# Second graph pass as products of a bf16 table of edge counts with h2 in three bf16 parts

## The diff under test

The path for edges that come sorted and not too uneven no longer ranks edges by src or scatters records. A table `count_d` in DRAM (row: dst node, column: src node, bf16, rows 8192 entries apart, 6272 of them used) holds how often each pair occurs. During the first pass ScalarE's queue clears it, 1.6 MB a turn, VectorE compares each edge with its 39 neighbours on either side to count equal pairs, and GpSimd scatters the counts, 128 entries of 2 bytes each, 782 scatters in place of 800 (301 during the pass, 481 behind it, and 7 staged ones between). ScalarE and VectorE split each tile of h2 into three bf16 parts in SBUF. The second pass takes 7 groups of 7 tiles of src; in each, 49 blocks of the table (128 rows by 896 columns) are loaded, and each 128 x 128 piece is the weights of two bf16 products: one of 512 columns (high and middle part of h2) and one of 256 (low part), summed over the 49 blocks in 7 banks. At the end of a group VectorE adds the two halves of each bank into X. The schedule of the second pass (ahead of the node tiles) and the gathers remain only on the path for other inputs.

```diff
-                    scatter_src(sidx[:, j:j + 1], srec[:, j, :], s_scat[h])
+                        if h == 0:
+                            eng.wait_ge(s_blank, (u - 2) * 16)
+                            standing(eng, apart_pool)
+                    scatter_count(sidx[:, j:j + 1], smany[:, j:j + 1], s_scat[h])
...
+            def fill_blank(j):
+                eng.wait_ge(s_blank, j * 16)
+                eng.dma_start(count_d[bass.ds(j * P, P), 0:BLOCKS * P].rearrange("p (k n) -> p k n", k=4),
+                              blank.bitcast(BF16).unsqueeze(1).to_broadcast([P, 4, BLOCKS * P // 4])).then_inc(s_blank, 16)
...
+                if j == 1:
+                    eng.wait_ge(s_fill, done + 1)
+                    around = bass.AP(pair.tensor, pair.offset + 1, [pair.ap[0], [1, 2 * NEAR - 1], [1, CUT]])
+                    eng.tensor_tensor(equal, around, own.unsqueeze(1).to_broadcast([P, 2 * NEAR - 1, CUT]),
+                                      ALU.is_equal).then_inc(s_fill, 1)
...
+                    eng.activation(flat(H3[0]), bank[4 + a][:, 0:H], ACT.Copy, scale=rs[:, bass.ds(t, 1)])
                     eng.activation(ob[:, a, :], bank[4 + a][:, 0:H], ACT.Copy,
                                    scale=rs[:, bass.ds(t, 1)]).then_inc(p2["out"], 1)
+                if "mid" in do:
...
+                    eng.activation(H3[1][:, bass.ds(t, 1), :].rearrange("p a n -> p (a n)"), rest1[:, a, :],
+                                   ACT.Copy).then_inc(p2["mid"], 1)
...
+                    def load_counts(g, k, u):
+                        lo, hi = GROUPS[g]
+                        j, n = u * LSET + k, BLOCKS * g + u * LSET + k
+                        wait(eng, e2["agg"], n - LSET + 1)
+                        eng.dma_start(Ab[:, (k + BLOCKS * g) % LSET, 0:(hi - lo) * P],
+                                      count_d[bass.ds(j * P, P), lo * P:hi * P]).then_inc(s_in2[(k + BLOCKS * g) % LSET], 16)
...
+                        eng.wait_ge(s_in2[a], v * 16 + 16)
+                        for i in range(hi - lo):
+                            if begin and g:
+                                eng.wait_ge(e2["add"], (GROUPS[g - 1][0] + i + 1) * 2)
+                            eng.matmul(bank[i][:, :].rearrange("p (k n) -> p k n", k=2), Ab[:, a, i * P:(i + 1) * P],
+                                       H2[:, :, bass.ds(j, 1), :].rearrange("p k a n -> p k (a n)"), start=begin, stop=False)
+                            ins = eng.matmul(bank[i][:, H:2 * H], Ab[:, a, i * P:(i + 1) * P],
+                                             H3[2][:, bass.ds(j, 1), :].rearrange("p a n -> p (a n)"),
+                                             start=False, stop=last)
+                        ins.then_inc(e2["agg"], 1)
...
-            schedule(chain, 1, 2)
-
-            def blocks_of_supertiles():
...
+                            for half in range(2):
+                                wait(eng, e2["add"], (lo + i) * 2 + half)
+                                eng.scalar_tensor_tensor(v, bank[i][:, half * H:(half + 1) * H], rs[:, lo + i:lo + i + 1], v,
+                                                         ALU.mult, ALU.add).then_inc(e2["add"], 1)
```

More of the change, by code:

```diff
@@ L54 @@
 EARLY = 7
-BURST = 10
 NSET = 4
@@ L60 @@
 EARLY_COUNTS = 10
+SHIFT = 13
+LINE = 1 << SHIFT
+NEAR = 40
+CUT = 23
+SLACK = 100.0
+GROUPS = tuple((7 * g, 7 * g + 7) for g in range(7))
 def wait(eng, sem, value):
@@ L114, in gnn_ffn_kernel @@
     DCOL = COLS // PAIRS
[L116 to L119, removed]
+    MOVE_FROM, MOVE_TO = 5, (NT - LSET) // LSET
     MOVED = MOVE_TO - MOVE_FROM
     HEAD = EARLY * (MOVED + 1)
-    FRONT = EARLY * (MIDDLE_TURNS + 2 - MOVE_FROM + 1)
-    assert ORDER_TURNS <= MOVE_TO and 2 * (HEAD - FRONT) <= COLS and 6 * FRONT <= COLS and 2 * BURST == 4 * (LSET - 3)
+    CUTS = -(-E // (P * CUT))
+    SCATTERS = CUTS * CUT
+    SPAN = CUT + 2 * NEAR
+    BLOCKS = GROUPS[-1][1]
+    assert BLOCKS * P >= N and N < LINE - 65 and P * CUT % 64 == 0 and CUTS + 2 < MOVE_TO and HEAD < SCATTERS
     half_of = lambda h: 4 if h == 0 else EARLY - 4
@@ L159, in gnn_ffn_kernel @@
         pos_src = col(10592, I32)
[L160 to L167, removed]
+        blank = R[:, 3200:3984]
+        near = R[:, 4400:4400 + CUTS * SPAN].bitcast(I32).rearrange("p (m n) -> p m n", n=SPAN)
+        many_all = R[:, 8192:8192 + SCATTERS // 2].bitcast(BF16)
+        equal = R[:, 8600:8600 + (2 * NEAR - 1) * CUT].rearrange("p (d c) -> p d c", c=CUT)
+        node_of, far_off = R[:, 10420:10420 + SPAN].bitcast(I32), R[:, 10525:10525 + CUT + NEAR]
+        cell_all = R[:, 10592:10592 + SCATTERS].bitcast(I32)
+        over, pair = R[:, 12592:12592 + CUT + NEAR], R[:, 12660:12660 + SPAN].bitcast(I32)
+        ahead_of = R[0:1, 8800:8800 + NT]
+        sooner, later, aside, change = (R[:, 7904 + 24 * k:7904 + 24 * k + CUT] for k in range(4))
+        aside, change = aside.bitcast(I32), change.bitcast(I32)
+        edge_i = R[0:1, 7604:7604 + 2 * NEAR + SCATTERS * P - E].bitcast(I32)
+        H3 = [XT[:, k, :].bitcast(BF16)[:, 0:NPAD * 2].rearrange("p (t n) -> p t n", n=H) for k in range(2)]
+        H2 = XT[:, :, :].bitcast(BF16)[:, :, 0:NPAD * 2].rearrange("p k (t n) -> p k t n", n=H)
+        H3.append(R[:, 0:NPAD].bitcast(BF16).rearrange("p (t n) -> p t n", n=H))
+        Ab = W[:, 0:LSET * 832].bitcast(BF16).rearrange("p (a n) -> p a n", a=LSET)
+        rest1 = W[:, 4096:5120].rearrange("p (a n) -> p a n", a=NSET)
         src_lo, src_hi = col(11392), col(12192, BF16, COLS // 2)
@@ L249, in gnn_ffn_kernel @@
         sidx = sb("sidx", [P, CHUNK], I32)
+        smany = sb("smany", [P, 8], BF16)
+        spare_i = sb("spare_i", [P, CUT], I32)
         srec = sb("srec", [P, CHUNK, 3], I32)
@@ L470, in load1 @@
                        .then_inc(s_ldr[a], 16)
-                steps(eng, load1, ("load", 0), count=count, ahead=LSET, before=stage_begin,
-                      fills=((MOVE_FROM, MIDDLE_TURNS + 2, stage_next, lambda: eng.wait_ge(s_srcpos, 2)),
-                             (MIDDLE_TURNS + 2, MOVE_TO, stage_next, None)))
+                steps(eng, load1, ("load", 0), count=count, ahead=LSET,
+                      fills=((0, 1, pairs_around, None), (1, MOVE_FROM, None, stage_begin),
+                             *((a, b, lambda j, u, ready=ready: stage_next(j, u, ready), None)
+                               for a, b, ready in ((MOVE_FROM, 13, 3), (13, 40, 11), (40, MOVE_TO, 14)))) if narrow else ())
             either(eng, 0, loads1)
@@ L633, in _, with counts_left @@
-            for h in range(2):
-                eng.wait_ge(s_scat[h], sent[h])
+            staged = 32 * (MOVED + 1)
+            def counts_left():
+                eng.wait_ge(s_blank, 16 * BLOCKS)
+                for c in range(EARLY):
+                    h = c // 4
+                    if c % 4 == 0:
+                        eng.wait_ge(s_staged[h], staged)
+                    scatter_count(sidx[:, c:c + 1], smany[:, c:c + 1], s_scat[h])
+                eng.wait_ge(s_many, CUTS)
+                for c in range(HEAD, SCATTERS):
+                    h = (c - HEAD) // CHUNK % 2
+                    if (c - HEAD) % CHUNK == 0:
+                        eng.wait_ge(s_scat[h], sent[h])
+                    scatter_count(cell_all[:, c:c + 1], many_all[:, c:c + 1], s_scat[h])
+                    sent[h] += 16
+                for h in range(2):
+                    eng.wait_ge(s_scat[h], sent[h])
@@ L635, in _, with scatter_src @@
+            counted = eng.value_load(flag_i[0:1, 1:2], min_val=0, max_val=1)
+            with eng.If(counted > 0):
+                counts_left()
+            with eng.Else():
+                eng.sem_inc(s_staged[0], staged)
             eng.sem_inc(s_order, 1)
             phase_end(eng, 5)
-            def gathers2(count, narrow):
-                steps(eng, lambda k, u, do: gather(k, u, erec, s_rec2, e2["agg"], 1, h2, s_g2), ("gather", 0),
+            def scatter_src():
+                eng.wait_ge(s_places, 2)
+                with eng.Fori(0, COLS // CHUNK) as t:
+                    eng.tensor_copy(sidx[0:ROWS, :], pos_src[:, bass.ds(t * CHUNK, CHUNK)]).then_inc(s_staged[0], 1)
+                    eng.tensor_copy(srec[0:ROWS, :, :], rec[:, bass.ds(t * CHUNK, CHUNK), :]).then_inc(s_staged[0], 1)
+                    eng.wait_ge(s_staged[0], t * 2 + (staged + 2))
+                    standing(eng, apart_pool)
+                    for c in range(CHUNK):
+                        where = bass.IndirectOffsetOnAxis(ap=sidx[0:ROWS, c:c + 1], axis=0)
+                        eng.indirect_dma_start(out=rec_s[:, :], out_offset=where, in_=srec[0:ROWS, c, :],
+                                               in_offset=None).then_inc(s_back, 16)
+                    eng.wait_ge(s_back, t * (16 * CHUNK) + 16 * CHUNK)
@@ L756, in step1, with blank_next, functions1 @@
                                    ACT.Copy).then_inc(e1["cT"], 1)
```

(145 more changed lines are left out.)

296 lines of the change are left out of this document (128 added, 168 removed).

## The computation

```python
# x: (6250, 256) f32; src, dst: (100000,), sorted by dst; edge_attr_50: (100000, 50)
x = x + L0_gnn(layernorm(x), edge_index, edge_weight, edge_attr_50, ...)   # first graph pass
x = x + L0_ffn(layernorm(x), ...)                                          # top half of the nodes
x = x + L1_gnn(layernorm(x), W, edge_index)                                # second graph pass
x = x + L1_ffn(layernorm(x), ...)                                          # two of eight experts

def L1_gnn(x, W, edge_index):                    # loops (n, n) are added to the edges
    deg = segment_sum(ones, src, N)
    h = x @ W.T
    msgs = (rsqrt(deg)[src] * rsqrt(deg)[dst])[:, None] * h[dst]
    return segment_sum(msgs, src, N)
```

## The kernel as it stood

| what | us |
|---|---|
| median of 3 runs (3769.53 to 3772.09) | 3770.18 |
| the profiled execution | 3773.85 |
| its span | 3772.2 |
| PE busy | 3278.8 (87%) |
| DVE busy | 2473.6 (66%) |
| POOL busy | 2396.4 (64%) |
| ACT busy | 1579.6 (42%) |
| mean DMA rate | 70 GB/s |

### Its profile

How to read it: one execution, slowest core, us unless ns; L and a number is a source line. 1 busy time by engine, 2 the same in 40 slices (tenths; PEclk the granted TensorE clock), 3 DMA queues, 4 the chain that set the end, 5 groups by cost and what they waited for, 6 DMA issues and landing times. The chain is left out here.

```text
span 3772.2 us, 77714 instructions
## 1 busy us (share of the span) xinstructions
PE 3278.8 (87%) x18548; PEld 2787.5 (74%) x18548; DVE 2473.6 (66%) x6708; ACT 1579.6 (42%) x3670; POOL 2396.4 (64%) x2440
## 2 busy tenths in 40 slices
PE   5899999999999999985799976777777777729997
PEld 3799999999999999973588854555555555518886
DVE  6699998888888877777322245666666666652444
ACT  6566666666666666635688842000000000023232
POOL 1356777777777777667777776777777777740000
PEclk9999999999999999996899988999999999969999
DMA  5333333333333333301000013333333333300000
GB/s 148 85 84 83 84 84 84 85 84 85 85 85 84 84 86 85 83 10 28 2 1 1 1 32 88 105 105 105 105 105 105 105 105 106 106 19 16 17 19 29
DMA packets 331444, 265.16 MB, mean 70 GB/s; under 512 B 250311, under 2 KB 280068, under 8 KB 331259
## 3 DMA queue, kind: packets, MB, share of 16 engines
q0 software_dynamic: 100816, 207.58, 19.6%
q1 hardware_dynamic: 225172, 52.63, 7.0%
q10 hardware_dynamic: 5396, 4.32, 0.4%
HBM read 241.68 MB, written 21.99 MB: 70 GB/s over the span
## 5 line engine op out<-in xcount | busy, mean ns | idle before, releaser
L594 POOL DMA_INDIRECT W<-h,erec x1564 | 1518.7, 971 | 673.8 <-issue 396.6
L1082 PE MATMUL bank<-W 128*128 128x256 f32 x3128 | 779.7, 392 | 231.5 <-DMA W<-h,erec 228.9
L1082 PEld LDWEIGHTS bank<-W 128*128 128x128 f32 x3128 | 564.2, 190 | 447.0 <-issue 353.5
L949 PE MATMUL bank<-m_sb,W 128*128 128x256 f32 x3128 | 738.1, 379 | 0.0
L949 PEld LDWEIGHTS bank<-m_sb,W 128*128 128x128 f32 x3128 | 593.5, 190 | 76.9
L599 POOL DMA_INDIRECT rec_s<-R x506 | 522.7, 1033 | 154.2 <-issue 154.2
L1656 DVE SCALAR_TENSOR_TENSOR X<-bank,rs,X 128x256 f32 x782 | 342.3, 479 | 360.2 <-PE bank L1082 359.8
L690 ACT ACTIVATE st<-st (+5 forms) x13 | 2.9, 220 | 1087.7 <-DVEq L1218 1087.6
L743 ACT ACTIVATE W<-bank 128x512 f32<-128x512 f32 x391 | 233.5, 597 | 525.2 <-PE bank L949 522.5
L960 PEld LDWEIGHTS bank<-W 128*128 128x128 f32 x3128 | 410.4, 192 | 21.6 <-DVE W L1358 1.5
L936 PE MATMUL bank<-W,m1e 101*128 101x128 f32 x3128 | 415.0, 276 | 0.0
(11 more groups left out here) (299 smaller groups left out, 3923.1 us busy)
## 6 DMA issues: line engine op xcount, KB each, us to landing
W<-h,erec POOLq DMA_INDIRECT x1564
attr<-in_edge_attr SPq DMA_DIRECT2D x390, 50.0 KB, 1.8
h<-W SPq DMA_DIRECT2D x100, 128.0 KB, 1.7
rec_s<-R POOLq DMA_INDIRECT x506, 2.1
erec<-rec_d SPq DMA_DIRECT2D x391, 3.0 KB
erec<-rec_s SPq DMA_DIRECT2D x391, 3.0 KB, 1.8
out_x<-W SPq DMA_DIRECT2D x24, 256.0 KB, 2.1
rec_s<-srec,sidx POOLq DMA_INDIRECT x294, 2.2
```

The source lines that it names most:

```text
L594: eng.indirect_dma_start(out=Gt[:, a % GSET, g, :], out_offset=None, in_=table[:, :], in_offset=where).then_inc(s_out[a % GSET], 16)
L949: ins = eng.matmul(bank[4 + b][:, g * H:(g + 1) * H], S1[:, b, k, g * P:(g + 1) * P], m2_sb[:, k, :], start=False, stop=(k == 1 and g == G ...
L1082: ins = eng.matmul(bank[b][:, j * H:(j + 1) * H], hot, Gt[:, a % GSET, g, :], start=(g == 0), stop=(g == GRP - 1))
```

## Measured

The kernel now needs 45.8% more time.

The changed kernel took 5496.19 us (5495.52 to 5498.29, 4 runs) against 3769.86 us before in the same comparison: 1.4579 times as long, 95% interval 1.4553 to 1.4604. Its profiled execution has a span of 5494.3 us.

A forecast was written before the change was run, and what follows sets the result against it. GpSimd's indirect gathers were taken to bound the second pass. Its 173 us gain and 25 us saved between the passes, from 3770, gave about 3572 us, predicted between 3530 and 3650.

The forecast's parts named there:

- the change removes all gathers of the second pass: Second pass: GpSimd's 782 indirect gathers, 1.26 us apart, bound it and all go, replaced by 2401 pairs of bf16 products.
- The strongest way to a slower end: Second pass: table rows 16 KB apart load at only 60 GB/s; pass 1310 us, kernel near 4075; any slower end 0.05.
- The pair of bf16 products: Second pass on TensorE: 512 columns at 0.22 us plus half that for 256, 0.32 to 0.33 us a pair.
- 0.03 us a load: Second pass: bf16 weight loads, from 24.2 us for 800, should hide under the products.
- 810 were forecast: Second pass: whole length about 810 us, with TensorE's products about 775 us and table loads 750 us just under TensorE.
- hide the clearing and counting within 10 us: First pass: bound by TensorE, it should absorb clearing and counting within 10 us either way.
- 25 us shorter: Between the passes: fewer scatters save 33 us, h2 splitting adds perhaps 20, the schedule goes; 25 us counted as saved.
- 25 scatters fewer: Behind the first pass: 25 fewer scatters at 1.34 us each, 33 us; the scatters were taken to set the second pass's start.
- 173 were forecast: Second pass: gain of 173 us, from 983 us down to about 810.
- the 5 forecast: Second pass: at six changes of group TensorE waits for 14 additions of 0.48 us each, some 5 us net.
- the 775 us: Second pass: TensorE's time for 2401 pairs of bf16 products at 0.32 to 0.33 us a pair.

## Looking back

### Why the prediction was wrong

**The main cause.** The forecast was 3572 us, 198 us faster; the changed kernel took 5496, 1726 us slower. The reason is that its table was never read. A made-up pair in front of the first edge carries dst node 0, as the first edge does; the test for nodes with more than 40 edges takes the two, 40 places apart, for one long node, and the whole second pass goes to the branch for other inputs. With the made-up pairs moved to nodes from 100 on, one constant and nothing else, the kernel took 3631.93 us, 1864 us less. With the other condition, that the edges stay within 100 nodes of an even spread, made impossible to fail, it still took 5495.87.

**The step that failed** is the sentence that the change removes all gathers of the second pass. It took for granted that the branch with the table runs, since the branch before it did. The forecast priced the new branch and never asked what a new condition does on these inputs. The strongest way to a slower end that it named, loads of the table at 60 GB/s and 4075 us, was a rival inside the wrong branch: with the table in use the loads brought 95 GB/s and TensorE waited for them once, 7.2 us ahead of the first product.

**Where the 1726 us are.** The branch taken has lost what hid its work. Scattering the records by src ran beside the first pass and the FFN before; now VectorE ranks the edges while GpSimd waits 254 us, and then GpSimd scatters 800 times from 2565 to 3900 us with nothing beside it. The second pass starts 1589.5 us later for that, and takes 440 supertiles in place of 391, at 2.55 us each, which makes up most of the 133 us that remain. Building the table, 782 scatters, is paid for and thrown away. TensorE's granted clock was 0.50 during the scattering and 0.60 in this second pass, 1.2 GHz for most of it, but it waits for gathers there, as before.

**What was right, with the table in use.** The pair of bf16 products was put at 0.32 to 0.33 us; TensorE's timeline has the first products of two successive pairs 0.32 to 0.33 us apart:

```profile
3159.32 0.38 PE L1193 MATMUL bank<-XT,W 128*128 128x512 bf16 x1
3159.54 0.27 PE L1195 MATMUL bank<-R,W 128*128 128x256 bf16 x1
3159.64 0.38 PE L1193 MATMUL bank<-XT,W 128*128 128x512 bf16 x1
3159.86 0.27 PE L1195 MATMUL bank<-R,W 128*128 128x256 bf16 x1
3159.97 0.38 PE L1193 MATMUL bank<-XT,W 128*128 128x512 bf16 x1
```

The weight loads, 99 ns each in the records, hide under them, but with little to spare beside a product of 256 columns: the forecast's 0.03 us a load was the busy time of 800 loads that overlap one another, and a single one of those takes 96 ns. The Trainium skill, in "TensorE: Matmul & The Clock Gate" under "Step-by-step: what each phase is for", says that TensorE pulls a weight load ahead of products in flight; the trace agrees: each load begins while the product before it runs (one of 0.10 us at 2400.36, with a product of 256 columns, 0.11 ahead of its own), with 0.22 us from a product of 512 columns to the next product and 0.11 us from one of 256. The second pass took 832 us (2335.9 to the end of the last addition at 3167.7) where 810 were forecast and 989 were needed before.

**Terms that were mis-sized.** Three, 56 us together by the traces: with the table in use the kernel gained 142 us on the one before, and the forecast was 198.

1. (33 us) The first pass was to hide the clearing and counting within 10 us; it grew by 33. Counting on VectorE, with two sums of 2.29 us and a comparison of 2.05 us in each of 34 turns of eight supertiles, makes one supertile in eight 0.8 us longer, 28 us in all; the rest is at the beginning of the pass. Making the comparison twice added 71 us (34 x 2.05 is 70). Clearing a second table added 23, while the counting ran and at the beginning, so the first table's clearing may have a share in the 33 that no run separates. The forecast looked at TensorE's busy time and not at the time by which VectorE may be late. The Trainium skill, in "VectorE: DVE Perf Modes" under "Rules for kernel authors", calls tensor_reduce, the operation of these sums, the slowest of that engine. Of these sums the trace agrees, 897 summed elements a partition took 2.29 us and 1817 compared ones 2.05 us, but that is their transposed view: sums over neighbouring elements took about half of that per element (the figures are below).

2. (7 us) The stage between the passes was to be 25 us shorter and is 18 shorter: 689 us from the last product of the first pass (1647.0) to the first of the second (2335.9), where the kernel before has 707 (1613.7 to 2320.3). The reason given, 25 scatters fewer, is only a part of it. At 1.34 us each those 25 would by estimate have put the last scatter near 2343; it starts at 2309 us, while the node tiles' last products end at 2329, so the scatters no longer set the start, and the node tiles do. The stretch ahead of the node tiles, where the second pass's schedule was dropped, is 18 us shorter (601 us from the last product of the first pass to the first node tile, before 619), TensorE's wait behind the tiles went from 23 to 7 us, and splitting h2 took 16 back: the 50 tiles last 81 us in place of 64. The first node tile before, then the first and the last with the table in use, and the first product on the table:

```profile
2233.04 1.54 PE L906 MATMUL bank<-ident,W 128*128 128x128 f32 x6 [4.78 <-DVE W L1230]
...
2248.02 1.51 PE L1019 MATMUL bank<-ident,W 128*128 128x128 f32 x6 [6.09 <-DVE W L1369]
...
2325.92 2.76 PE L1032 MATMUL bank<-wA,W 128*128 128x256 f32 x12
2335.91 0.61 PE L1193 MATMUL bank<-XT,W 128*128 128x512 bf16 x1 [7.23 <-DMA W<-count_d]
```

3. (16 us) The second pass gained 157 us where 173 were forecast: it is 22 longer than the 810, and the pass before, with its last additions, was 989 and not 983. The pass goes through the source nodes in seven groups, and at each of the six changes the waits for VectorE's additions into X cost 5.6 us beyond the products' own time, near the 5 forecast. What the forecast put at nothing is the clock. In each change TensorE, which has been waiting, gets half its clock (1.2 GHz) for a few microseconds, and so it does when the pass begins; its mean over the stage is 0.98. While products wait for additions the slower clock costs nothing: those waits come to the same 5.6 us at every change, though the stretches of half clock differ in length. Behind the waits pairs start up to 0.64 us apart in place of 0.325, which comes to 11 us over the pass. The pairs at 0.325 us, where the 775 us took 0.323, make 5 more. In a change of group the products of 512 columns take 0.39 us in the records and then 0.61 and 0.63:

```profile
2454.32 0.39 PE L1193 MATMUL bank<-XT,W 128*128 128x512 bf16 x1 [0.54 <-DVE X L1752]
...
2455.36 0.61 PE L1193 MATMUL bank<-XT,W 128*128 128x512 bf16 x1 [0.54 <-DVE X L1752]
...
2456.39 0.61 PE L1193 MATMUL bank<-XT,W 128*128 128x512 bf16 x1 [0.21 <-DVE X L1752]
...
2457.01 0.63 PE L1193 MATMUL bank<-XT,W 128*128 x1
...
2457.65 0.63 PE L1193 MATMUL bank<-XT,W 128*128 x1
```

### What to carry to other kernels

When a change puts its gain behind a test of the data, work the test out on the real input first, padding and both ends of the arrays included, and afterwards look for the new branch's instructions in the groups before reading any time: 1662 gathers where 782 were due told the story here. A branch for other inputs that has lost its overlap can cost far more than the gain (1726 us against 142), so its price and the chance of taking it belong in the forecast. An engine that is not the bottleneck has room only up to its lateness in each turn: three operations of 2 us in one turn of eight supertiles delayed TensorE, though VectorE, busy 375 of 400 us there, still had a little room on average.

### What the runs showed of the hardware that was not expected

A sum over a transposed view (23 results from 39 values each, the values of one result 23 elements apart) took 2.55 ns per element read (2292 ns for 897), the comparison 1.13 ns (2053 ns for 1817). The same trace tells that the view makes the difference and not the sum: the same operation with 15 results from 50 neighbouring values each took 1.24 ns per element (934 ns for 750):

```profile
L1518 DVE TENSOR_REDUCE R<-R 128x23 f32<-128x897 f32 x34 | 77.9, 2292 | 0.0
...
L1628 DVE TENSOR_REDUCE W<-W 128x15 f32<-128x750 f32 x8 | 7.5, 934 | 0.3
```

At that rate each of the counting's sums would take about 1.1 us, an estimate from these two lines that no run tried.

The table's loads read 128 pieces of 1792 bytes that lie 16 KB apart, 343 times 224 KB; they landed 2.5 us after their issue in the median and kept up at 95 GB/s with 0.33 of the DMA engines' time. The spacing of the rows, which the forecast feared, did not show. Writing 128 entries of 2 bytes by an indirect DMA took GpSimd as long as writing 125 records of 12 bytes: both 0.97 us in the median between the two passes, beside busy engines. In the branch for other inputs, where GpSimd scattered the same records with nothing beside it, each of the 800 scatters took 1.17 us or more; the runs do not show why.

A stream of products of 512 and 256 bf16 columns, each with its own weights, stayed at 0.216 and 0.109 us. A product of f32 operands with 256 columns leaves two records, which start 0.22 us apart at the full clock (eight of L1062 from 792.69 us on, the next product at 794.41): it holds TensorE as long as two bf16 products of 512. The Trainium skill, in "TensorE: Matmul & The Clock Gate" under "Back-to-back issue gap", gives about 131 ns as the sustained spacing for 512 columns in a stream with weight loads, and about 216 ns for the isolated gap; here the stream itself ran at the latter, and the measurement decides.
